# Sixteen instead of twenty embedding tables looked up by TensorE, and an earlier burst of gathers

**Profiler page.** The page is one execution under the profiler, slowest core; times in us unless marked ns, Lnnn a source line. Parts: engine busy times, 40 slices in busy tenths (PEclk is TensorE's granted clock), DMA queues, the critical chain, the costliest instruction groups (busy, mean ns, idle before and its releaser), DMA issues.

```text
span 907.0 us, 17604 instructions
## 1 busy us (share of the span) xinstructions
PE 859.4 (95%) x6452; PEld 510.4 (56%) x6452; DVE 802.1 (88%) x1428; ACT 613.5 (68%) x1607; POOL 404.5 (45%) x328
## 2 busy tenths in 40 slices
PE   2999999988799999999999999999999999999997
PEld 1666666522264646565556555665656565656566
DVE  6999999999689999998999898999999999999941
ACT  1334333337667887878787787888888888888882
POOL 0787876264344445554545444454454455300000
PEclk9999999999899999999999999999999999999988
DMA  3366456879988888888898888898888889888300
GB/s 128 132 142 155 121 155 196 247 173 260 244 258 246 242 241 242 245 243 246 233 264 230 251 224 255 242 264 243 253 244 254 255 254 251 244 253 246 91 1 1
DMA packets 146107, 192.05 MB, mean 212 GB/s; under 512 B 115314, under 2 KB 123254, under 8 KB 128036
## 3 DMA queue, kind: packets, MB, share of 16 engines
q1 hardware_dynamic: 132620, 182.46, 69.4%
q0 software_dynamic: 10368, 5.33, 4.3%
q10 hardware_dynamic: 3032, 3.13, 1.0%
HBM read 175.64 MB, written 20.21 MB: 216 GB/s over the span
## 4 chain that ended last, share of the span: by engine, by line
PE 38%; DVE 17%; DMA 13%; SPq 3%; issue 2%; ACT 1%; ACTq 0%; DVEq 0%
PE hidden L421 19%; DVE blocks L755 15%; DMA copies<-xt 12%; PE sums L446 6%; PE sums L463 6%; SPq L341 3%; PE sums L488 3%; DVE turned L777 2%; PE sums L468 2%; PE sums L478 1%; PE sums L480 1%; DMA xt<-emb 1%; PE sums L495 1%; ACT arena L611 0%; PE hidden L446 0%
## 5 line engine op out<-in xcount | busy, mean ns | idle before, releaser
L395 POOL DMA_INDIRECT emb<-in_tbl,ids_tile x324 | 404.3, 1248 | 384.4 <-PE hidden L421 283.4
L755 DVE TENSOR_TENSOR blocks<-copies 117x512 f32<-117x512 f32 x840 | 518.2, 687 | 60.3 <-DMA copies<-xt 28.2
L421 PE MATMUL hidden<-blocks,w_pairs 117*64 117x512 f32 x1792 | 428.9, 607 | 18.0 <-DVE blocks L755 13.3
L611 ACT ACTIVATE arena<-sums 64x480 f32<-64x480 f32 (+2 forms) x936 | 293.7, 314 | 138.9 <-PE sums L446 124.0
L421 PEld LDWEIGHTS hidden<-blocks,w_pairs 117*64 117x64 f32 x1792 | 150.2, 137 | 221.8 <-DVE blocks L755 93.5
L446 PEld LDWEIGHTS sums<-xdiag,turned 64*103 64x103 f32 x2000 | 98.9, 168 | 77.8 <-issue 30.4
L599 ACT ACTIVATE xdiag<-turned 32x468 f32<-32x468 f32 (+1 forms) x256 | 118.8, 464 | 4.0 <-DVE turned L731 0.9
L446 PE MATMUL sums<-xdiag,turned 64*103 64x78 f32 x2000 | 112.9, 258 | 1.3
L582 ACT ACTIVATE hid_high<-hidden 32x512 f32<-32x512 f32 x128 | 75.3, 589 | 11.7 <-PE hidden L421 9.8
L463 PE MATMUL sums<-arena,weights 128*128 128x128 f32 x640 | 79.7, 280 | 1.3 <-DVE weights L832 1.3
L512 PE MATMUL hidden<-arena,weights 125*96 125x512 bf16 (+1 forms) x268 | 60.3, 381 | 17.8 <-DVE arena L818 17.8
(11 more groups left out here) (49 smaller groups left out, 505.2 us busy)
## 6 DMA issues: line engine op xcount, KB each, us to landing
copies<-xt SPq DMA_DIRECT2D x448, 312.0 KB
blocks<-hot_t SPq DMA_DIRECT2D x20, 500.0 KB
emb<-in_tbl,ids_tile POOLq DMA_INDIRECT x324
xt<-emb SPq DMA_DIRECT2D x32, 160.0 KB, 14.5
xt<-xt SPq DMA_DIRECT2D x16, 304.0 KB
hot_kept_rows<-rows SPq DMA_DIRECT2D x10, 480.0 KB, 10.6
emb<-hot_kept_rows SPq DMA_DIRECT2D x15, 320.0 KB, 5.9
xt<-emb SPq DMA_DIRECT2D x32, 96.0 KB
```

Source lines behind the costliest of these rows:

```text
L395: pool.indirect_dma_start(out=emb[u][:, f * D:(f + 1) * D], out_offset=None, in_=tables[f], in_offset=bass.IndirectOffsetOnAxis(ap=ids_til ...
L421: mm = nc.tensor.matmul(hidden[64 * c:64 * c + 64, k % 2, bank, :], w_pairs[0:ROWS, t, bank * HALF_HID:bank * HALF_HID + HID], blocks[0:RO ...
L611: op = nc.scalar.activation(out[:, :, cols].rearrange("p h (u b) -> p h u b", u=2), g[rows, i], ACT.Copy)
L755: op = nc.vector.tensor_tensor(blocks[0:ROWS, at + c, :], a[:, cols], b[:, cols], ALU.mult)
```

**Timings so far.**

| | before |
|---|---|
| time, median of 3 | 905.79 us (905.19 to 907.2) |
| profiled execution: time / span | 908.85 us / 907.0 us |
| TensorE busy | 859.4 us (95%) |
| VectorE busy | 802.1 us (88%) |
| ScalarE busy | 613.5 us (68%) |
| GpSimd busy | 404.5 us (45%), 324 gathers |
| moved by DMA | 192.05 MB, mean 212 GB/s |
| granted TensorE clock, mean | 0.987 |

**Computes.**

```python
e = jnp.stack([tbl_0[ids[:, 0]], ..., tbl_38[ids[:, 38]]], axis=1)      # (2048, 39, 32)
def _cin_layer(h0, h, W):
    Wr = W.reshape(F0, Fi, K)
    return jnp.einsum('bid,bjd,ijk->bkd', h0, h, Wr)
conv1 = _cin_layer(x, x, W1)                  # K = 128
hidden1, final1 = conv1[:, :64, :], conv1[:, 64:, :]
conv2 = _cin_layer(x, hidden1, W2)            # K = 128
z = jnp.sum(jnp.concatenate([final1, conv2], axis=1), axis=2)
h = jnp.concatenate([z, dense_ctx], axis=1)
h = jnp.maximum(h @ W_top1 + b_top1, 0.0)     # 208 -> 512
h = jnp.maximum(h @ W_top2 + b_top2, 0.0)     # 512 -> 256
y = h @ W_top3
```

**Change tried.**

`HOT` loses four tables of 1250 rows, so that TensorE looks up 16 and GpSimd gathers 23 features a tile. The first part of a tile's spill is now its first 19 features, 16 hot and 3 gathered, so it waits for both. The first 12 gathers of tile 0 wait for no look-up; the other 27 and the 23 of tile 1 wait so that two are released by each look-up. The places in SyncE's order where tile 0 is spilled and its copies are loaded move with the shorter list.

```diff
--- before.py
+++ after.py
@@ -46,7 +46,7 @@
 SPREAD = 2 * sum(GROUPS[:2])
 DENSE = 16
 
-HOT = [0, 4, 10, 13, 16, 26, 28, 29, 34, 35, 36, 3, 5, 8, 9, 12, 18, 20, 21, 22]
+HOT = [0, 4, 10, 13, 16, 26, 28, 29, 34, 35, 36, 3, 5, 8, 9, 12]
 ORDER = HOT + [f for f in range(F) if f not in HOT]
 N_HOT = len(HOT)
 N_HOT_1000 = 11
@@ -61,11 +61,11 @@
 PART_WORDS = 3 * RAW_WORDS
 RAW_AT = TABLES * PART_WORDS
 KEPT = N_HOT // 2
-COPIES_FREE = 32
+COPIES_FREE = LOOKUPS - 8
 ONES_PLACE = [j % 3 if j < COPIES_FREE else 2 if j % 2 == 0 else 0 for j in range(LOOKUPS)]
 ONES_LAST = [max((i for i in range(j) if ONES_PLACE[i] == ONES_PLACE[j]), default=None) for j in range(LOOKUPS)]
 
-PARTS = [slice(0, N_HOT), slice(N_HOT, 32), slice(32, F)]
+PARTS = [slice(0, 19), slice(19, 32), slice(32, F)]
 
 T1 = 512
 T2 = 256
@@ -222,9 +222,9 @@
         PAIRS_A_CHUNK = STEPS * BANKS
         PAIRS_A_TILE = 2 * PAIRS_A_CHUNK
         GATHERS = F - N_HOT
-        FIRST_SPILLED = [11, 13, 15]
-        FIRST_LOADED = 17
-        BURST = 1
+        FIRST_SPILLED = [10, 12, 13]
+        FIRST_LOADED = 14
+        AT_ONCE = 12
 
         def pairs_done(chunk, t, bank):
 
@@ -244,7 +244,8 @@
         def gathers(tile, s):
 
             part = PARTS[s]
-            return (part.stop - part.start) * (tile // 2 + 1)
+            each = part.stop - max(part.start, N_HOT)
+            return each * (tile // 2 + 1) if tile % 2 else part.stop - part.start + each * (tile // 2)
 
         def hot_loads(tile):
 
@@ -282,7 +283,7 @@
                     sp.wait_ge(spilled[u], 16 * SPILLS * (tile // 2))
                 else:
                     for m in range(2):
-                        sp.wait_ge(hot_kept[m], 16 * KEPT // 2)
+                        sp.wait_ge(hot_kept[m], 16 * ((KEPT + 1 - m) // 2))
                 sp.dma_start(emb[u][:, 0:N_HOT * D], hot_kept_rows[tile]).then_inc(hot_rows_loaded[u], 16)
 
             def next_ids(p, u):
@@ -300,9 +301,8 @@
                                 sp.wait_ge(copied[v][k % len(x_copy[v])], loads_done(v, tile - 2, k))
                 for s in some:
                     part = PARTS[s]
-                    if s or tile == 0:
-                        sp.wait_ge(gathered[u][s], 16 * gathers(tile, s))
-                    else:
+                    sp.wait_ge(gathered[u][s], 16 * gathers(tile, s))
+                    if s == 0 and tile:
                         sp.wait_ge(hot_rows_loaded[u], 16 * hot_loads(tile))
                     if s == len(PARTS) - 1:
                         sp.wait_ge(spilled_first[u], 16 * 2 * (p + 1))
@@ -352,10 +352,10 @@
                         spill(0, 0, [FIRST_SPILLED.index(n)])
                     if n == FIRST_LOADED:
                         sp.wait_ge(spilled[0], 16 * SPILLS)
-                    if FIRST_LOADED <= n < FIRST_LOADED + 3:
+                    if n >= FIRST_LOADED:
                         load_copy(0, 0, 0, LOAD_ORDER[n - FIRST_LOADED])
-                load_copy(0, 0, 0, LOAD_ORDER[3])
-                load_copy(0, 0, 0, LOAD_ORDER[4])
+                for v in LOAD_ORDER[N_HOT - FIRST_LOADED:]:
+                    load_copy(0, 0, 0, v)
                 keep(KEPT - 3)
                 load_copy(0, 0, 1, 0)
                 load_copy(0, 0, 1, 1)
@@ -385,28 +385,31 @@
 
         @block.gpsimd
         def _(pool):
-            def look_up(u, features, during=None, step=0):
-                for at, f in enumerate(features):
-                    if at % BURST == 0 and during is not None and at:
-                        pool.wait_ge(hid_pairs, pairs_done(2 * during, 0, 0) + at * PAIRS_A_TILE // GATHERS)
-                    if at % BURST == 0 and during is None and step + at:
-                        pool.wait_ge(hot_looked, step + at * 2 // 3)
-                    s = [part.start <= f < part.stop for part in PARTS].index(True)
-                    pool.indirect_dma_start(
-                        out=emb[u][:, f * D:(f + 1) * D], out_offset=None, in_=tables[f],
-                        in_offset=bass.IndirectOffsetOnAxis(ap=ids_tile[u][:, f:f + 1], axis=0),
-                    ).then_inc(gathered[u][s], 16)
+            def gather(u, f):
+                s = [part.start <= f < part.stop for part in PARTS].index(True)
+                pool.indirect_dma_start(
+                    out=emb[u][:, f * D:(f + 1) * D], out_offset=None, in_=tables[f],
+                    in_offset=bass.IndirectOffsetOnAxis(ap=ids_tile[u][:, f:f + 1], axis=0),
+                ).then_inc(gathered[u][s], 16)
 
             pool.wait_ge(ids_loaded[0], 16)
-            look_up(0, range(F))
+            for f in range(F):
+                if f >= AT_ONCE:
+                    pool.wait_ge(hot_looked, (f - AT_ONCE) // 2 + 1)
+                gather(0, f)
             pool.wait_ge(ids_loaded[1], 16)
-            look_up(1, range(N_HOT, F), step=2 * F // 3)
-            for p in range(PAIRS - 1):
-                for u in range(2):
-                    pool.wait_ge(ids_loaded[u], 16 * (p + 2))
-                    pool.wait_ge(xt_ready, 2 * p + u + 1)
-                    pool.wait_ge(spilled[u], 16 * SPILLS * (p + 1))
-                    look_up(u, range(N_HOT, F), during=2 * p + u)
+            for at, f in enumerate(range(N_HOT, F)):
+                pool.wait_ge(hot_looked, (F - AT_ONCE + at) // 2 + 1)
+                gather(1, f)
+            for tile in range(2, TILES):
+                u = tile % 2
+                pool.wait_ge(ids_loaded[u], 16 * (tile // 2 + 1))
+                pool.wait_ge(xt_ready, tile - 1)
+                pool.wait_ge(spilled[u], 16 * SPILLS * (tile // 2))
+                for at, f in enumerate(range(N_HOT, F)):
+                    if at:
+                        pool.wait_ge(hid_pairs, pairs_done(2 * (tile - 2), 0, 0) + at * PAIRS_A_TILE // GATHERS)
+                    gather(u, f)
 
         @block.tensor
         def _(pe):
@@ -722,10 +725,9 @@
             def turn_x(p, u):
                 tile = 2 * p + u
                 for s in range(len(PARTS)):
-                    if s or tile == 0:
-                        dve.wait_ge(gathered[u][s], 16 * gathers(tile, s))
-                    else:
-                        dve.wait_ge(hot_rows_loaded[u], 16 * hot_loads(tile))
+                    dve.wait_ge(gathered[u][s], 16 * gathers(tile, s))
+                if tile:
+                    dve.wait_ge(hot_rows_loaded[u], 16 * hot_loads(tile))
                 if since(tile, 2):
                     dve.wait_ge(gram_filled, 2 * N_GROUPS * (tile - 1))
                 nc.vector.transpose(gst[u][:, :, HID:GS].rearrange("p r f -> p f r"),
```

**Estimate beforehand.** TensorE and VectorE were taken to bound the look-up stage, TensorE the loop. From 905.8 us, 35.5 for removed look-ups came off and 1 was added for early gathers and denser DMA: 871.3; predicted 871, range 867 to 877.

**Outcome.** Change in run time: -3.4%.

The changed kernel takes 873.11 us (median of 8 runs, 871.59 to 878.59) against 905.59 us (8 runs, 902.82 to 907.2): a ratio of 0.9655, 95% interval 0.9629 to 0.968. That is 32.5 us less; 871 with a range of 867 to 877 had been forecast, so it lies inside.

What follows compares the result with a forecast made beforehand.

Steps and rivals of the forecast that it cites:

- What bounds each stage: Look-up stage: TensorE and VectorE both full, 49.28 and 49.76 of 50 us; loop: TensorE, 430.35 us busy in 433.92.
- four more gathers a tile: Loop: GpSimd at 1.12 us a gather, so 23 take 26 of a tile's 43 us and stay off the path.
- The term that was mis-sized: Look-up stage: 160 of 712 one-hot matmuls go, at 0.222 us each, saving 35.5 us, all on the path.
- The sum: Whole kernel: 905.8 us less 35.5 for removed look-ups plus 1 allowed for losses, giving 871.3 us.
- The term for the rest: Stretch from 176 to 280 us after the look-ups: moves forward unchanged, its loads gated by distance from the last look-up.
- 1 us of loss: Start and transition: 1 us allowed for twelve gathers at once and a denser DMA.
- 16 idle us of this stretch: From 176 to 280 us: TensorE idle 16 us, waiting mostly for copies from DMA at 0.84 of its share.
- 62 gathers at 1.92 us: Look-up stage: GpSimd's gathers take 119 us, ending near 122, before the look-ups; tile 0 has its rows near 78.
- The danger that the forecast named: Gathers delay VectorE's comparisons and first tiles' copies; the later stretch loses over 36 us more, kernel 908 us; slower 0.03.

**Why the prediction was right.**

**The main cause is the work taken out of the look-up stage.** Most of the 32.5 us is gained because eight look-ups fewer are made, one after another on an engine that is full: in the trace TensorE goes over to the hidden matmuls at 147.4 us instead of 176.4. Sixteen tables without the burst of early gathers already take 0.9708 of the time before (0.9653 to 0.9764), about 26 us less, against 0.9690 with it on the same chip (0.9628 to 0.9751). The new pacing of the gathers (twelve at once, then two for each look-up) alone, with twenty tables, gave 0.9914 (0.9883 to 0.9946), 7.8 us less; from there to the changed kernel's 0.9655 it is about 23 us. So the tables are worth some 23 to 26 us, each known to about 5. What the pacing adds lies between the 1.6 us by which the two kernels with sixteen tables differ and the 7.8 us with twenty; the runs don't fix it closer.

**What bounds each stage was read rightly.** In the look-up stage TensorE and VectorE were both busy for over 49 of 50 us, so that work had to be taken from both; the change does, 160 matmuls from one and 80 comparisons from the other. In the loop TensorE was busy 430 of 434 us and GpSimd 207, so four more gathers a tile had room. Leaving those four out again from tile 2 on gave 0.9668 (0.9633 to 0.9703), no faster than the changed kernel's 0.9655.

**The term that was mis-sized is the look-up stage.** The sum had 35.5 us for it, by 0.222 us a matmul; the stage (first look-up matmul to first hidden matmul) went from 158.7 to 129.3 us, 29.4 us. The rate held: a table of ten blocks takes 8.77 us (matmuls from 119.83 to 128.60 us in the changed kernel), and four such are 35.1. What the forecast missed is a side effect of a line in the diff. The one-hot blocks go round three places until look-up `COPIES_FREE`, then round two. `COPIES_FREE` went from 32 to 24; 32 leaves 2 when divided by three and 24 leaves 0, and so the first look-up in the ring of two (24) wanted the place that the last of the ring of three (23) held. VectorE stood still 3.85 us and TensorE 3.88 us, and the clock fell to 0.71 in the 5 us after, so that the next 20 matmuls took 5.44 us in place of 3.96. Shifting the ring by two places took the stall away: the look-ups ended 5.3 us earlier, at 142.1 us, and the stage was 34.6 us shorter than before, within 1 us of the forecast.

**The term for the rest was wrong too, and the other way.** The stretch after the look-ups was taken to move forward unchanged, with 1 us of loss allowed for the burst of gathers and a denser DMA. From the first hidden matmul until tile 2 was turned it took 84.0 us before and 80.9 after: a gain. With twenty tables the new pacing of the gathers, burst included, saved 7.8 us where a loss had been allowed. This stretch is not tied to the last look-up alone, but also to SyncE's queue of spills and copies, which starts well before. The load of tile 1's hot rows (those that the look-ups made), behind which tile 1 is spilled and copied, came at 185.5 us before and at 151.6 after: 33.9 us earlier, with look-ups that ended 29.0 earlier. Three edits show the same. With twenty tables a stall of the same kind in the ring made the look-ups end 7.6 us later, but that load came only 2.8 us later and the kernel was no slower (1.0015, 0.9984 to 1.0047). The new pacing alone left the end of the look-ups where it was and turned tile 2 8.4 us earlier. With the ring mended the look-ups ended 5.3 and 5.2 us earlier than in the changed kernel, that load came 2.6 and 2.7 us earlier, and tile 2 was turned at 228.4 and 225.6 us, against 228.3 with the stall.

The forecast called TensorE's 16 idle us of this stretch mostly a wait for copies. The waits from 176 to 280 us of the kernel before show this at one remove: TensorE waits for VectorE's products, and VectorE for copies in about half of its idle time (us in total, times, longest):

```profile
PE hidden L421 <- DVE blocks L755: 12.8, 11, 4.6
DVE blocks L755 <- DMA copies<-xt: 8.9, 7, 2.5
DVE blocks L755 <- issue: 6.8, 2, 5.3
```

**That the sum came so close is in part luck.** By the two traces the two errors, 6.1 us too much and 4.1 too little (3.1 gained where 1 was to be lost), nearly cancelled; the tail's 1.9 us and the loop's -1.5, both within what such traces scatter by (78.9 to 81.0 us for the tail, 559.5 to 570.0 from tile 2 to tile 15), make up what is left of the difference. The mechanism, work taken off two full engines, with room for the gathers in the loop, was right.

**The end of GpSimd's gathers came out as forecast, in part by luck too.** 62 gathers at 1.92 us should have ended near 122 us, and tile 0's near 78; the last of tile 1 ended at 124.0 and the last of tile 0 at 78.8. But the 62 took 1.53 us each (94.7 us); the first twelve, until 18.2 us, took 0.99 each. The rest of the time was 0.30 us between gathers and waits for look-ups, which the sum did not have. Where VectorE was full, from 50 to 100 us, a gather cost the same before and after: 39.42 us for 21 and 43.30 for 23, 1.88 us each.

**What stays open.** Whether mending the ring gains anything at the end: two comparisons gave 4.2 and 3.9 us, each within its uncertainty, while a stall of the same kind cost the kernel with twenty tables nothing that could be measured. And how much the pacing adds with sixteen tables: without the burst SyncE issues its first copies 8.4 us later (108.81 against 100.43) and tile 2 is turned 5.2 us later, but the time differs by only 1.6 us, within its uncertainty. The first part of the spill, now 19 features, and the places in SyncE's order were changed together with the tables and were not tried alone. The danger that the forecast named, gathers that hold up VectorE and the copies, did not come: VectorE was busy 49.76 of 50 us from 50 to 100 in both kernels, and tile 2 was turned 32.1 us earlier.

**What to carry to other kernels.**

When the size of a stage changes, go through every ring of buffers in it, and ask at the first use after each switch who used that place last; a count that leaves 2 when divided by the length of the ring and one that leaves 0 have different answers. Price removed work by the engine that is full, but read the stretch after it from the queue that feeds it: a stage that waits for transfers gains only what those transfers gain, and a stall ahead of it can be free, as the 7.6 us with twenty tables were. Where one queue issues everything in order, waits in it can be worth moving even when no engine is idle at that time: 7.8 us with twenty tables, but nothing that could be told with sixteen.

**What the hardware showed.**

A gather costs GpSimd very different times in the same kernel. Of the 62 gathers in the look-up stage of the changed kernel eight took 3.58 us or more, up to 5.47; most of the others took 0.94 to 1.3 us. While VectorE stood still, from 102.0 to 105.9 us, they took 0.94 us each:

```profile
95.75 5.47 POOL L390 DMA_INDIRECT emb<-in_tbl,ids_tile  x1 [0.30 <-issue]
101.53 0.94 POOL L390 DMA_INDIRECT emb<-in_tbl,ids_tile  x1 [0.30 <-PE hidden L515]
102.77 0.94 POOL L390 DMA_INDIRECT emb<-in_tbl,ids_tile  x1 [0.30 <-issue]
104.02 0.94 POOL L390 DMA_INDIRECT emb<-in_tbl,ids_tile  x1 [0.30 <-issue]
105.27 0.94 POOL L390 DMA_INDIRECT emb<-in_tbl,ids_tile  x1 [0.30 <-issue]
...
109.38 4.39 POOL L390 DMA_INDIRECT emb<-in_tbl,ids_tile  x1 [0.30 <-issue]
```

It is GpSimd that is held up: VectorE's blocks of ten comparisons took 4.04 us beside a gather of 5.47 us (97.06) as well as when GpSimd had none (128.58, 4.05 us). The Trainium skill, SBUF — State Buffer, section "Who interferes with whom", says that `tensor_scalar` can take a port pair which GpSimd needs to write its DMA descriptors, and that the other engine then waits for the whole instruction. The trace agrees with the direction; no run here varied VectorE's operation to prove that cause.

The loop has a pace of 43.04 us a tile and now and then falls out of it. In the changed kernel's trace tiles 3 to 6 were turned 45.0, 45.0, 46.9 and 43.1 us after the ones before; in the first trace of the mended ring all from there on came at 42.9 to 43.2, in its second again some at up to 45.5. That is 7.6 us between two traces (567.2 and 559.6 from tile 2 to tile 15), as much as the runs of one kernel spread (871.59 to 878.59), and is why a difference of 4 us needs many runs. What makes a tile late is not known.
